# Two attention layers over a graph: two steps fewer in query halves, adding DMAs for the low halves of y, idle matmuls ahead of the first scores, and new issue orders

## The chip, the cores and the metric

The kernel runs on all 8 cores of one Trainium2 chip. Each core handles 512 of the 4096 queries by itself; nothing is exchanged between cores. The metric is the device time in microseconds (us) of the slowest core, from one launch. Lower is better.

## What is computed

Layer 0 normalizes x, takes the scores of every query with every key, squeezes them by tanh, exponentiates, multiplies by the 0/1 adjacency matrix and averages the values. Layer 1 does cosine attention against a fixed matrix y under the same adjacency.

```python
h = relu(layernorm(x))                       # x: 4096 x 128, adj: 4096 x 4096 of 0 and 1
n = norm(h)
A = exp(8 * tanh((h @ h.T / (n @ n.T)) * b / 8)) * adj
x = x + (A / rowsum(A)) @ h @ W.T + bias
h = relu(layernorm(x))
cos = (h / norm(h)) @ (y / norm(y)).T
P = softmax(cos + (1 - adj) * -1e10)
out = x + 0.5 * (P @ y) + 0.5 * h
```

## The kernel before

**Tiles.** A core holds its 512 queries as 4 tiles of 128 ("own" tiles, `x_res`), and meets the 4096 keys as 32 tiles of 128, in 8 groups `g` of 4 tiles. All of the adjacency for its queries is held in SBUF (`adj`, 1 MB a group). The work is cut into 32 steps. A full step takes 2 key tiles by all 512 queries, a half step 4 key tiles by 256 queries (half `h` 0 or 1); both make 128 x 1024 weights. Layer 0 is steps 0 to 15: six full ones, then groups 3 to 7 for h=0 and again for h=1. Layer 1 is steps 16 to 31: groups 0 to 4 for h=0 (16 to 20), the same for h=1 (21 to 25), then six full steps (26 to 31). Half steps let layer 1 begin with half 0 of the queries while half 1 is still in layer 0.

**One step.** TensorE makes the scores `S` (two PSUM buffers). ScalarE turns them into weights in one of 5 `wts` buffers (tanh and, as a second pass `exps`, exp in layer 0; exp alone in layer 1). VectorE multiplies by the adjacency (`mask`). TensorE adds `wts` times the values into `O`. This product runs either in fp32 straight from `rows` (in layer 0 for the value groups 0 to 5; in layer 1 for the steps of `F32_STEPS`) or split: `wts` is cut into a bf16 upper part and an fp16 remainder that VectorE computes (`low`), and three 16-bit matmuls a tile take the place of one fp32 matmul. A split step needs `low`; an fp32 step doesn't.

**Splitting y.** The keys of layer 1 are y transposed, as an fp16 high part and an fp16 low part: `keys[1][:, 0]` is cast by a DMA from GpSimd (`cast_yT`), `keys[1][:, 1]` is `low_yT` on VectorE, y_T minus the high part, for which SP's queue also loads y_T in fp32 into 4 slots. The values are y in rows: `split_yv` on ScalarE makes the high part and `low_yv` on VectorE the low one.

**The turn between the layers.** For each half h: `copy_att` (ScalarE) takes the finished sums from PSUM, TensorE transposes them (`turn_att`), ScalarE copies (`copy_att_T`), TensorE multiplies by W (`project`), VectorE makes the new x and its centred, rectified row (`residual` to `square_1`), GpSimd the reciprocal length (`len_1`), VectorE the query (`make_q1`), TensorE transposes it (`turn_q1`), ScalarE and VectorE split it (`split_q1`, `low_q1`). Then scores of layer 1 for that half can start.

**The opening.** Own tiles 0 and 1 come by SP's queue, 2 and 3 by ScalarE's. VectorE takes mean and variance of all four, centres two and squares two; ScalarE centres and squares the other two. GpSimd makes the reciprocal length (`inv`), then the queries are made (`make_q0`), transposed (`turn_q0`) and copied (`copy_q0`, `split_q0`), and scores(0) starts.

**Order.** Each engine runs its list in order; semaphores are the only tie between engines. The lists are written out from five tables (`TENSOR_AT`, `SCALAR_AT`, `VECTOR_AT`, `POOL_AT`, `DMA_AT`) that give each operation a beat; step i's scores, weights and mask stand at beat 8 i. A beat is only a place in the list:

```python
step_of = lambda beat: [beat // 8] if beat % 8 == 0 and 0 <= beat // 8 < NS else []
...
for beat in BEATS:
    for i in step_of(beat):
        scores(i)
...
    for h in due(TENSOR_AT["turn_q1"], beat):
        turn_q1(h)
    for i in due(TENSOR_AT["products"], beat):
        products(i)
```

Of the kernel before, what the change touches and what calls it, by code (L numbers as in the profile page):

```python
# [35 lines left out]
SPLIT_FROM = (12, 20)  # L36
F32_STEPS = (16, 17, 20, 31)
# [3 lines left out]
CAST_VALUES = ()  # L41
WARM = 4
WARM_FIRST = 0
WARM_SECOND = 0
# [6 lines left out]
    warm=[],  # L51
    turn_keys=[None, 6, 10, 22, 39, 51, 63, 72],
    turn_att=[108, 139],
    project=[118, 139],
    turn_q1=[126, 159],
    products=[25, 43, 48, 54, 54, 58, 74, 83, 94, 103, 103, 118, 124, 124, 126, 133, 157, 157, 168, 190, 200,
        206, 211, 220, 236, 239, 278, 278, 288, 291, 299, 299],
# [21 lines left out]
    low_keys=[None, None, 3, 12, 37, 44, None, None],  # L79
    low_yT=[56, 87, 92, 124, 127, 140, 168, 184],  # L80
    low_yv=[89, 89, 126, 127, 131, 189, 221, 246],
    low_q0=[-34],
    stats_x=[None, -70, -59, -56, -12, 0, 10, 12],
    mean_x=[None, -66, -55, -44, -10, 11, 11, 25],
    var_x=[-68, -60, -51, -25, -5, 12, 26, 31],
    norm_x=[None, -47, -46, -11, 5, 23, 33, 40],
    square_x=[None, -15, -12, None, None, None, 46, 49],
    low_x=[None, None, None, None, None, None, 45, 47],
    scale_x=[-42, -2, 2, 23, 42, 46, 50, 56],
    sum_y=[53, 92, None, None, None, None, None, None],  # L90
    max_y=[57, 123, 128, 135, 138, 172, 205, 212],
    low=[None, None, None, None, None, None, None, None, None, 77, 83, None, None, None, 118, 122, None, None,
        149, 165, None, 168, 182, 206, 209, 217, 229, 238, 239, 243, 244, None],
    sum_1=[91, 132],
    residual=[97, 132],
    stats_1=[97, 133],
    mean_1=[100, 133],
    square_1=[101, 135],
    max_1=[104, 136],
    make_q1=[118, 140],  # L100
    low_q1=[121, 144],
    half_1=[117, 145],
    base_1=[137, 265],
    centre_1=[100, 133],
# [29 lines left out]
def two_layers(nc, x_keys, x_own, y_keys, yT, adjT, WT, bias, b, out):  # L134
# [6 lines left out]
    GT = 4  # L141
    NG = NT // GT
# [42 lines left out]
    with ExitStack() as ctx:  # L185
# [19 lines left out]
        stats = [sb(f"stats_x{i}", [P, GT, 6], F32) for i in range(2)]  # L205
        mv = sb("mv", [P, NT, 2], F32)
# [42 lines left out]
        adj_in = [one(f"adj_in{g}") for g in range(NG)]  # L249
        yT_hi_in = [one(f"yT_hi_in{g}") for g in range(NG)]  # L250
        y_hi_in = [one(f"y_hi_in{g}") for g in range(NG)]
        (x_in_rest, const_in, w_in, rows_out, cols_ready, twos_ready, ident_ready, idle_ready, x_bias, b_ready,
         x0_shift, x0_h_act, x0_ss_act, q0_f_act, x_stats, x_mv, x_var, x_rstd, x_shift, x_h, x_h_act, x_hi, x_lo, x_ss, x_inv, x_scale, x_turned, x_keys_ready,
# [7 lines left out]
            x_in_rest const_in w_in rows_out cols_ready twos_ready ident_ready idle_ready x_bias b_ready  # L261
            x0_shift x0_h_act x0_ss_act q0_f_act x_stats x_mv x_var x_rstd x_shift x_h x_h_act x_hi x_lo x_ss x_inv x_scale x_turned x_keys_ready
# [16 lines left out]
                            else (y_hi, sum(k not in CAST_VALUES for k in range(g + 1))))  # L279

# [18 lines left out]
        def _(sp):  # L299
# [4 lines left out]
            def load_adj(g):  # L304
                sp.dma_start(adj[:, group(g), :], adjT[g]).then_inc(adj_in[g], 16)
# [809 lines left out]
```

## Time and profile before

| | us |
|---|---|
| median of 3 runs | 122.8 |
| lowest and highest of them | 121.59, 125.37 |
| the profiled execution, its own time | 121.53 |
| its span on the slowest core (cores: 118.1 to 119.9) | 119.9 |

| engine | busy us | share of the span |
|---|---|---|
| TensorE matmuls (PE) | 105.4 | 88% |
| VectorE (DVE) | 105.6 | 88% |
| ScalarE (ACT) | 91.2 | 76% |
| GpSimd (POOL) | 38.7 | 32% |

The span runs from the first to the last instruction of one core in one profiled execution; 1.6 us of that execution's own time lie outside it. Line numbers (L466) are those of the kernel before. Of the shares, none says which engine sets the time: they are averages over stages, and the stages are read one by one below.

### The profile page before, as it was taken

Reading aid. Unit: us, or ns where it says so; the run is one execution under the profiler, and the core shown is the slowest. Engines: PE = TensorE matmul, PEld = TensorE weight load, DVE = VectorE, ACT = ScalarE, POOL = GpSimd, SP = SyncE. Lnnn points to the kernel's source line nnn. Section 1 sums busy time; section 2 is a strip of 40 time slices with the busy share of each in tenths; the row PEclk is TensorE's granted clock in tenths of the full one; section 3 lists DMA queues with packets and bytes.
Section 4 is the critical chain, followed back from the end, with each engine's and each line's share of the span. In section 5 each row is a group of like instructions: output and inputs, shape, how many; then the busy total and the mean of one; then the engine's idle time right before and its main releaser. Section 6 shows DMA issues by size and latency. Waiting matters only on the chain.

```text
span 119.9 us, 3385 instructions; the slowest of 8 cores (118.1 to 119.9 us)
## 1 busy us (share of the span) xinstructions
PE 105.4 (88%) x1006; PEld 89.0 (74%) x1006; DVE 105.6 (88%) x296; ACT 91.2 (76%) x236; POOL 38.7 (32%) x50
## 2 busy tenths in 40 slices
PE   0064999999999899999998896999999999999990
PEld 0043455759999799998997884998899776859980
DVE  0479999999999895998989978899999999999952
ACT  1365979999999999999999567977997587565000
POOL 5036485325591375000028044373015063000000
PEclk9999999999999999999999999999999999999999
DMA  1899999990399999996027596000000000000002
GB/s 34 199 278 295 336 219 309 317 254 3 109 221 298 311 280 326 228 300 195 3 32 245 94 237 184 5 0 5 0 5 0 5 0 0 0 5 0 0 5 88
DMA packets 12117, 16.27 MB, mean 136 GB/s; under 512 B 707, under 2 KB 10052, under 8 KB 11076
## 3 DMA queue, kind: packets, MB, share of 16 engines
q1 hardware_dynamic: 10512, 14.62, 42.0%
q0 software_dynamic: 1152, 1.05, 6.4%
q10 hardware_dynamic: 436, 0.39, 1.0%
q8 instruction: 9, 0.15, 0.5%
q14 instruction: 8, 0.07, 0.2%
HBM read 16.84 MB, written 0.26 MB: 143 GB/s over the span
## 4 chain that ended last, share of the span: by engine, by line
PE 65%; DVE 11%; ACT 8%; issue 7%; DMA 3%; POOL 3%; DVEq 1%; ACTq 0%; POOLq 0%
PE O L466 16%; PE S L433 8%; PE S L435 8%; PE S L434 8%; PE S L423 7%; PE O L471 5%; PE O L475 5%; PE O L473 4%; DVE wts L843 3%; DMA x_res<-x_own 3%; ACT wts L637 2%; PE T L352 2%; ACT wts L630 1%; ACT wts L623 1%; POOL key_scale L1037 1%
## 5 line engine op out<-in xcount | busy, mean ns | idle before, releaser
L843 DVE TENSOR_TENSOR wts<-adj,wts 128x1024 f32<-128x1024 f32 x32 | 38.8, 1220 | 2.5 <-ACT wts L637 1.3
L466 PE MATMUL O<-rows,wts 128*128 128x129 f32 x256 | 30.9, 275 | 0.0
L466 PEld LDWEIGHTS O<-rows,wts 128*128 128x128 f32 x256 | 29.8, 191 | 0.7 <-issue 0.5
L630 ACT ACTIVATE wts<-S,key_scale 128x256 f32<-128x256 f32 (+1 forms) x52 | 23.0, 544 | 7.9 <-PE S L435 3.8
L433 PE MATMUL S<-q_T,keys 128*128 128x256 f16 (+1 forms) x96 | 27.8, 290 | 0.5 <-issue 0.4
L435 PE MATMUL S<-q_T,keys 128*128 128x256 f16 (+1 forms) x96 | 27.9, 290 | 0.0
L434 PE MATMUL S<-q_T,keys 128*128 128x256 f16 (+1 forms) x96 | 27.9, 290 | 0.0
L623 ACT ACTIVATE wts<-S,key_scale 128x256 f32<-128x256 f32 (+1 forms) x52 | 23.8, 574 | 0.6 <-PE S L423 0.6
L475 PE MATMUL O<-vals,wts_lo 128*128 128x129 f16 x128 | 22.4, 219 | 0.0
L471 PE MATMUL O<-vals,wts 128*128 128x129 f16 x128 | 22.4, 221 | 0.0
L473 PE MATMUL O<-vals,wts 128*128 128x128 f16 x128 | 22.4, 218 | 0.0
L850 DVE TENSOR_TENSOR wts_lo<-wts 128x1024 f16<-128x1024 f32 x16 | 19.3, 1219 | 0.3
L1037 POOL TENSOR_TENSOR key_scale<-sq_len,neg_half 128x4 f32<-128x4 f32 x8 | 11.3, 1412 | 23.8 <-DVE sq_len L816 23.8
L637 ACT ACTIVATE wts<-wts,shift_col 128x1024 f32<-128x1024 f32 x16 | 18.8, 1196 | 0.2
L1037 POOL TENSOR_TENSOR inv<-sq_len,neg_half 128x4 f32<-128x4 f32 x8 | 8.3, 1040 | 16.6 <-DVE squares L768 5.8
L473 PEld LDWEIGHTS O<-vals,wts 128*128 128x128 bf16 x128 | 12.6, 98 | 0.5
L471 PEld LDWEIGHTS O<-vals,wts 128*128 128x128 bf16 x128 | 12.5, 97 | 0.6
L475 PEld LDWEIGHTS O<-vals,wts_lo 128*128 128x128 f16 x128 | 12.3, 96 | 0.0
L433 PEld LDWEIGHTS S<-q_T,keys 128*128 128x128 f16 x96 | 9.4, 98 | 3.6 <-issue 1.3
L435 PEld LDWEIGHTS S<-q_T,keys 128*128 128x128 f16 x96 | 9.4, 98 | 2.8
L1037 POOL TENSOR_TENSOR rstd<-var_eps,neg_half 128x4 f32<-128x4 f32 x8 | 9.2, 1153 | 5.5 <-DVE var_eps L721 5.5
L434 PEld LDWEIGHTS S<-q_T,keys 128*128 128x128 f16 x96 | 9.4, 98 | 2.0
(93 smaller groups left out, 142.7 us busy)
## 6 DMA issues: line engine op xcount, KB each, us to landing
adj<-adjT SPq DMA_DIRECT2D x8, 1024.0 KB, 12.5
y_T<-yT SPq DMA_DIRECT2D x8, 256.0 KB, 10.1
rows<-y_keys SPq DMA_DIRECT2D x8, 256.0 KB, 6.5
rows<-x_keys SPq DMA_DIRECT2D x7, 256.0 KB, 5.9
keys<-yT POOLq DMA_DIRECT2D x8, 128.0 KB, 7.5
out<-x_res ACTq DMA_DIRECT2D x2, 128.0 KB, 1.8
x_res<-x_own SPq DMA_DIRECT2D x1, 128.0 KB, 3.4
x_res<-x_own ACTq DMA_DIRECT2D x1, 128.0 KB, 3.6
```

Of the source, the lines that this page charges most:

```text
L433: nc.tensor.matmul(o, k[:, 0, :], q[:, 0, :], start=True, stop=False)
L434: nc.tensor.matmul(o, k[:, 0, :], q[:, 1, :], start=False, stop=False)
L435: last = nc.tensor.matmul(o, k[:, 1, :], q[:, 0, :], start=False, stop=True)
L466: last = nc.tensor.matmul(o, wts[i % SLOTS][:, c], rows[:, t0 + j, 0:D + 1], start=first and j == 0 and u % HALF == 0, stop=final and j == ...
L471: nc.tensor.matmul(o, hi[:, c], v[:, 0, 0:D + 1], start=first and j == 0 and u % HALF == 0, stop=False, skip_group_check=True)
L473: nc.tensor.matmul(o[:, 0:D], hi[:, c], v[:, 1, 0:D], start=False, stop=False, skip_group_check=True)
L475: last = nc.tensor.matmul(o, lo[:, c], v[:, 0, 0:D + 1], start=False, stop=final and j == n - 1, skip_group_check=True)
L623: last = nc.scalar.activation(e[:, c], S[i % 2][:, c], ACT.Tanh, scale=key_scale[0][:, t0 + j:t0 + j + 1])
L630: last = nc.scalar.activation(e[:, c], S[i % 2][:, c], ACT.Exp, scale=key_scale[1][:, t0 + j:t0 + j + 1])
L637: nc.scalar.activation(e[:, :], e[:, :], ACT.Exp, scale=8.0, bias=shift_col[:, 0:1]).then_inc(exp_ready, 1)
L843: nc.vector.tensor_tensor(w, adj[:, t0:t0 + n, u0 * P:(u0 + un) * P], w, ALU.mult).then_inc(wts_ready, 1)
L1037: nc.gpsimd.tensor_tensor(out_, in_, neg_half[:, 0:in_.shape[1]], ALU.pow).then_inc(ready, 1)
```

## The change

- **Steps.** `SPLIT_FROM` goes from (12, 20) to (12, 16): layer 1 has groups 0 to 3 for h=0 (steps 16 to 19), the same for h=1 (20 to 23), then eight full steps (24 to 31). Eight of its steps are halves where ten were. Step 20 leaves `F32_STEPS` and becomes a split step.
- **y keys, low part.** For groups 2 to 7 `low_yT` and the fp32 load of y_T go. ScalarE writes minus the high part into the low buffer (`negate_yT`) and a DMA issued by GpSimd adds the fp32 y onto it (`add_yT`).
- **y values.** For groups 6 and 7 the high part is cast by a DMA (`cast_yv`), and the low part is made by `negate_yv` and `add_yv`. `split_yv` and `low_yv` remain for groups 0 to 5.
- **Opening.** Own tiles 0 to 2 come by SP's queue and are handled by VectorE, tile 3 by ScalarE's queue and ScalarE, which takes the mean by a sum of its own. 20 idle matmuls stand ahead of the first transposes, 10 ahead of `turn_q0`, 8 between it and scores(0).
- **Adjacency** is loaded in 16 pieces of 0.5 MB where it was 8 of 1 MB, and all loads of x go ahead of it.
- **The tables** are new.

```diff
-SPLIT_FROM = (12, 20)
-F32_STEPS = (16, 17, 20, 31)
+SPLIT_FROM = (12, 16)
+F32_STEPS = (16, 17, 31)
+ADD_KEYS = (2, 3, 4, 5, 6, 7)
+ADD_VALUES = (6, 7)
+CAST_VALUES = (6, 7)
-WARM = 4
-WARM_FIRST = 0
-WARM_SECOND = 0
+WARM = 2
+WARM_FIRST = 10
+WARM_SECOND = 5
...
-    warm=[],
+    warm=[-70, -67, -35, -7],
...
-    turn_q1=[126, 159],
+    turn_q1=[124, 156],
...
+    negate_yT=[None, None, 124, 127, 136, 146, 155, 179],
...
+    add_yT=[None, None, 97, 99, 115, 128, 132, 148],
...
-            sp.dma_start(x_res[:, 0:GT // 2, :], x_own[:, 0:GT // 2, :]).then_inc(x_in[0], 16)
+            sp.dma_start(x_res[:, 0:OWN, :], x_own[:, 0:OWN, :]).then_inc(x_in[0], 16)
...
-                    pe.wait_ge(yT_lo, g + 1)
+                    pe.wait_ge(*yT_low(g))
...
             def centre_0():
 
+                act.wait_ge(x_in_rest, 16)
+                nc.scalar.activation(squares_a[:, 0, :], x_res[:, OWN, :], ACT.Copy,
+                                     accum_out=sum_own[:, :]).then_inc(x0_sum, 1)
+                act.wait_ge(x0_sum, 1)
+                nc.scalar.activation(shift[:, OWN:GT], sum_own[:, :], ACT.Copy, scale=-1.0 / D).then_inc(x0_shift, 1)
...
+            def negate_yT(g):
+                act.wait_ge(*yT_high(g))
+                nc.scalar.activation(keys[1][:, 1, cols(g)], keys[1][:, 0, cols(g)], ACT.Copy,
+                                     scale=-1.0).then_inc(yT_minus, 1)
...
+            def add_yT(g):
+                pool.wait_ge(yT_minus, 1 + sum(k in ADD_KEYS for k in range(g)))
+                pool.dma_start(keys[1][:, 1, cols(g)], yT[g], accum_op=ALU.add).then_inc(yT_lo_in[g], 16)
```

An idle matmul is this one of `keep_warm` (from it and in a pair a call, as WARM is 2 now); it writes columns of `O` that nothing reads:

```python
nc.tensor.matmul(O[:, h, FREE:512], idle[:, 0:P], idle[:, 0:512 - FREE], start=first and n == 0,
                 stop=True, skip_group_check=True)
```

**Where instructions moved.** TensorE, the start of its list, before (L352 transposes of a group's rows, L366 spreads b and bias, L373 transposes of the own queries, L423 fp32 scores):

```order
L352 MATMUL T<-ident,rows 128x128 x4
L366 MATMUL O<-row_in,ones_row 128x129
L373 MATMUL T<-ident,q_f 128x128 x4
L423 MATMUL S<-q_T,keys 128x512 x2
L352 MATMUL T<-ident,rows 128x128 x4
```

The same place now:

```order
L509 MATMUL O<-idle 128x254 x20
L371 MATMUL T<-ident,rows 128x128 x4
L385 MATMUL O<-row_in,ones_row 128x129
L509 MATMUL O<-idle 128x254 x10
L392 MATMUL T<-ident,q_f 128x128 x4
L509 MATMUL O<-idle 128x254 x8
L442 MATMUL S<-q_T,keys 128x512 x4
L371 MATMUL T<-ident,rows 128x128 x8
```

Idle matmuls stand in three places, and scores(0) and (1) are ahead of the transposes of groups 1 and 2.

TensorE around `turn_q1(1)`, before: the products of steps 16 and 17 one behind the other (L466, weights buffers 1 and 2), the transposes (L398), then scores(20), which is of half 0, and scores(21), the first of half 1:

```order
L434 MATMUL S1<-q_T1,keys1 128x256
L435 MATMUL S1<-q_T1,keys1 128x256
L466 MATMUL O<-rows,wts1 128x129 x8
L466 MATMUL O<-rows,wts2 128x129 x8
L398 MATMUL T1<-ident,q_f 128x128 x2
L433 MATMUL S0<-q_T1,keys1 128x256
L434 MATMUL S0<-q_T1,keys1 128x256
```

Now the products of step 17 alone stand there, those of 16 one step earlier, and scores(20) behind the transposes is of half 1:

```order
L453 MATMUL S1<-q_T1,keys1 128x256
L454 MATMUL S1<-q_T1,keys1 128x256
L485 MATMUL O<-rows,wts2 128x129 x8
L417 MATMUL T1<-ident,q_f 128x128 x2
L452 MATMUL S0<-q_T1,keys1 128x256
L453 MATMUL S0<-q_T1,keys1 128x256
```

The step of half 0 that stood between `turn_q1(1)` and the first scores of half 1 is gone.

GpSimd from the reciprocal length of half 0 to that of half 1, before (L1062 is `cast_yT`):

```order
L1037 TENSOR_TENSOR q_len<-sq_len_own,neg_half 128x2
L1062 DMA keys<-yT 128x512 x2
L1037 TENSOR_TENSOR key_scale<-sq_len,neg_half 128x4 x3
L1037 TENSOR_TENSOR q_len<-sq_len_own,neg_half 128x2
L1037 TENSOR_TENSOR rstd<-var,neg_half 128x2
```

The same stretch now (L1104 `cast_yT`, L1107 `cast_yv`, L1111 `add_yT`):

```order
L1079 TENSOR_TENSOR q_len<-sq_len_own,neg_half 128x2
L1111 DMA keys<-yT 128x512 x2
L1079 TENSOR_TENSOR key_scale<-sq_len,neg_half 128x4
L1104 DMA keys<-yT 128x512 x2
L1079 TENSOR_TENSOR key_scale<-sq_len,neg_half 128x4 x2
L1111 DMA keys<-yT 128x512
L1107 DMA vals<-y_keys 128x4x128 x2
L1104 DMA keys<-yT 128x512
L1079 TENSOR_TENSOR q_len<-sq_len_own,neg_half 128x2
```

Three adding DMAs, each behind a wait for ScalarE, and five casts stand between the two `len_1` where two casts did.

## Rows read from the trace of the kernel before

**Rows 1.** Busy time by stretch of the span (columns named in the first row)

```profile
core 1: us, PE busy (x) PEld busy (x) DVE busy (x) ACT busy (x) POOL busy (x), PEclk, DMA share, GB/s
...
24.00:45.00 21.00, 20.58 (x182) 18.39 (x181) 20.36 (x78) 21.00 (x56) 10.48 (x12) 1.00 0.77 212
45.00:66.00 21.00, 20.38 (x207) 19.19 (x204) 18.62 (x42) 20.74 (x41) 5.00 (x6) 1.00 0.69 189
...
94.00:108.00 14.00, 14.00 (x149) 9.76 (x147) 13.74 (x16) 9.46 (x24) 2.85 (x2) 1.00 0.01 2
```

**Rows 2.** Timeline of the opening: start us, us, engine, line, operation

```profile
7.08 1.09 PE L352 MATMUL T<-ident,rows 128*128 128x128 f32 x4 [7.08 <-ACT rows L548]
7.87 1.03 POOL L1037 TENSOR_TENSOR inv<-sq_len,neg_half 128x4 f32<-128x4 f32 x1 [5.24 <-ACT squares_a L552]
9.88 1.09 PE L373 MATMUL T<-ident,q_f 128*128 128x128 f32 x4 [0.99 <-ACT q_f L560]
11.07 0.60 ACT L588 ACTIVATE q_T<-T 128x512 f32<-128x512 f32 x1 [1.33 <-PE T L373]
```

**Rows 3.** Chain that ended last, its first scores: start us, us, what

```profile
11.81 3.75 PE S L423 x4
...
16.09 1.72 PE S L423 x4
17.81 0.44 PE T L352 x4
```

**Rows 4.** Timeline of ScalarE and VectorE up to the first weights and mask

```profile
13.42 1.65 ACT L523 ACTIVATE rows<-rows,shift,rstd 128x128 f32<-128x128 f32 x4
15.72 1.27 ACT L623 ACTIVATE wts<-S,key_scale 128x512 f32<-128x512 f32 x2 [0.65 <-PE S L423]
...
19.40 1.22 DVE L843 TENSOR_TENSOR wts<-adj,wts 128x1024 f32<-128x1024 f32 x1
```

**Rows 5.** Timeline of ScalarE at the turn to layer 1

```profile
66.77 0.39 ACT L651 ACTIVATE q_T<-T 128x256 f16<-128x256 f32 x1 [0.73 <-PE T L398]
...
69.89 0.63 ACT L600 ACTIVATE vals<-rows 128x512 f16<-128x512 f32 x1 [1.56 <-DMA rows<-y_keys]
70.42 1.55 ACT L630 ACTIVATE wts<-S,key_scale 128x256 f32<-128x256 f32 x4
71.85 0.40 ACT L642 ACTIVATE att<-O 128x258 f32<-128x258 f32 x1
```

**Rows 6.** Chain that ended last, the start of scores(18)

```profile
74.23 0.18 PE S L433
```

**Rows 7.** Timeline of all engines around the transposes of half 1's queries

```profile
79.50 0.47 DVE L914 TENSOR_SCALAR q_f<-c,q_len 128x128 f32<-128x128 f32 x2
...
80.43 0.38 PE L398 MATMUL T<-ident,q_f 128*128 128x128 f32 x2
...
80.77 0.27 PE L433 MATMUL S<-q_T,keys 128*128 128x256 f16 x1
...
81.40 0.42 DVE L920 TENSOR_TENSOR q_T<-T,q_T 128x256 f16<-128x256 f32 x1 [0.29 <-ACT q_T L651]
```

**Rows 8.** Tile keys: landing of GpSimd's two casts of 64:67, then of all eight

```profile
DMA to landing us min/median/max: 5.6/5.6/5.6
...
DMA to landing us min/median/max: 5.6/7.5/13.2
```

**Rows 9.** Groups by line and shape: busy us, mean ns of one

```profile
L823 DVE TENSOR_TENSOR keys<-y_T,keys 128x512 f16<-128x512 f32 x8 | 5.5, 684 | 0.0
L600 ACT ACTIVATE vals<-rows 128x512 f16<-128x512 f32 x8 | 4.9, 626 | 1.6 <-DMA rows<-y_keys 1.6
```

**Rows 10.** Timeline of TensorE: an fp32 step, a split step, the next scores

```profile
91.44 1.95 PE L466 MATMUL O<-rows,wts 128*128 128x129 f32 x16
93.22 0.22 PE L471 MATMUL O<-vals,wts 128*128 128x129 f16 x1
...
94.59 0.38 PE L433 MATMUL S<-q_T,keys 128*128 128x512 f16 x1
```

More of the change, by code:

```diff
@@ L76 @@
+    split_yT=[None, None, None, None, None, None, None, None],
+    split_yv=[81, 91, 125, 131, 142, 192, None, None],
+    square_y=[None, None, 120, 127, 145, 162, 194, 196],
+    copy_att=[100, 128],
+    copy_att_T=[103, 133],
+    split_q1=[120, 154],
+    values_0=[-14],
 )
 VECTOR_AT = dict(
-    low_keys=[None, None, 3, 12, 37, 44, None, None],
-    low_yT=[56, 87, 92, 124, 127, 140, 168, 184],
-    low_yv=[89, 89, 126, 127, 131, 189, 221, 246],
+    low_keys=[None, None, -8, 15, 29, 36, None, None],
@@ L82 @@
+    low_yT=[57, 90, None, None, None, None, None, None],
+    low_yv=[90, 90, 124, 129, 141, 188, None, None],
     low_q0=[-34],
[L83 to L104, printed above, removed]
@@ new lines @@
+    max_y=[81, 112, 120, 125, 141, 168, 192, 214],
+    low=[None, None, None, None, None, None, None, None, None, 74, 82, None, None, None, 112, 121, None, None,
+        147, 157, 165, 178, 184, 184, 199, 214, 219, 234, 234, 234, 240, None],
+    sum_1=[95, 124],
+    residual=[96, 130],
+    stats_1=[96, 131],
+    mean_1=[96, 132],
+    square_1=[102, 136],
+    max_1=[107, 140],
+    make_q1=[116, 142],
+    low_q1=[120, 146],
+    half_1=[281, 281],
+    base_1=[287, 296],
+    centre_1=[96, 135],
@@ L141, in two_layers @@
     GT = 4
+    OWN = 3
     NG = NT // GT
@@ L687, in _ @@
                     split_yv(g)
+                for g in due(SCALAR_AT["negate_yT"], beat):
+                    negate_yT(g)
+                for g in due(SCALAR_AT["negate_yv"], beat):
+                    negate_yv(g)
                 for g in due(SCALAR_AT["square_y"], beat):
@@ L705, in stats_x @@
                     dve.wait_ge(x_mv, g - 1)
-                for u in range(GT):
-                    if g == 0 and u == GT // 2:
-                        dve.wait_ge(x_in_rest, 16)
+                for u in range(GT if g else OWN):
                     row = x_res[:, u, :] if g == 0 else rows[:, g * GT + u, 0:D]
@@ L714, in mean_x @@
                 dve.wait_ge(x_stats, g + 1)
-                for u in range(GT):
+                for u in range(GT if g else OWN):
                     last = nc.vector.bn_aggr(mv[:, g * GT + u, :], stats[g % 2][:, u, :])
@@ L743, in centre_0 @@
                 dve.wait_ge(x_mv, 1)
-                nc.vector.tensor_scalar(shift[:, HALF:GT], mv[:, HALF:GT, 0], -1.0, None, ALU.mult).then_inc(x0_shift, 1)
-                for t in range(HALF):
+                for t in range(OWN):
                     last = nc.vector.tensor_scalar(rows[:, t, 0:D], x_res[:, t, :], mv[:, t, 0:1], 0.0, ALU.subtract,
@@ L765, in square_x @@
                     dve.wait_ge(x_ss, g)
-                for u in range(GT if g else HALF):
+                for u in range(GT if g else OWN):
                     t = g * GT + u
@@ L836, in mask @@
                 if i < L1 and u0 == 0:
-                    dve.wait_ge(adj_in[t0 // GT], 16)
+                    for a in range(t0 * 2 // GT, (t0 + n) * 2 // GT):
+                        dve.wait_ge(adj_in[a], 16)
                 if layer == 0:
```

149 lines of the change are left out of this document (90 added, 59 removed).

## The prediction

> **What bounds the kernel now.** The shares of busy time come first, to see what they don't say: TensorE, VectorE and ScalarE all stand at 76% to 88%. So the second view is busy time by stretch, which shows two regimes [rows 1]. In layer 0 (24 to 66 us) ScalarE is the fullest: 21.00 of 21.00 us, then 20.74 of 21.00, with TensorE at 20.58 and 20.38. Three engines are nearly full there, and whoever is let go early runs into the next one. In layer 1 (94 to 108 us) TensorE is busy for 14.00 of 14.00 us, VectorE for 13.74, and ScalarE has room (9.46). The chain that ended last says the same: 65% of the span on TensorE. A microsecond taken off VectorE in layer 1 is therefore worth nothing by itself; one taken off TensorE there is worth itself.
>
> The third view is the timeline of the two places where TensorE stands still. In the opening it waits for the queries, and what it does then is slow: the four pieces of scores(0) take 3.75 us, those of the next step 1.72 us [rows 3]. That is a factor of two, the 1.2 GHz level against the 2.4 GHz level, although the column of the granted clock prints 1.00 throughout; the durations decide. Ahead of the slow scores TensorE had only short work with gaps of about 1 us [rows 2]. The other place is the turn between the layers, a chain across five engines [rows 5 to 7].
>
> **The opening.** Three terms.
>
> *Queries earlier.* The reciprocal length starts at 7.87 us, released by ScalarE's squares [rows 2]. ScalarE now has one tile of its own, whose mean it takes itself, and VectorE centres and squares three. I put the end of VectorE's three squares at 7.2 to 7.3 us, so the length 0.6 us earlier. Bounds: nothing (three of the tiles now come by one queue and may land later) and 0.8.
>
> *Fast transposes.* `turn_q0` took 1.09 us [rows 2]; four such transposes at the high clock take 0.44 us [rows 3]: 0.65 us less, if the idle matmuls have raised the clock. The first twenty lie in a wait that lasts until 7.08 us [rows 2]. Twenty-four 16-bit matmuls of 129 columns take 1.37 us [rows 10], so one of 254 columns takes 0.11 us at the high clock and 0.22 at the low one: at most 4.4 us, over before the rows are there. The ten ahead of `turn_q0` lie in the wait for the queries. The eight behind it lie in ScalarE's copy of them, 0.60 us and its latencies [rows 2]; they cost at most 0.1 us.
>
> *Fast scores.* scores(0) falls from 3.75 to 1.72 us, 2.0 us less [rows 3].
>
> So TensorE is 0.6 + 0.65 + 2.0 = 3.2 us ahead behind scores(0). That is not what layer 0 gains. The first tanh can start at 12.4 us where it was 15.72, but the 1.65 us of `rectify_x(2)` behind it wait for VectorE, whose list of statistics and norms is as long as it was and now has the statistics of group 5 and the low keys of group 2 ahead of mask(0) as well. I follow the lists with these durations: `rectify_x(2)` ends near 15.3 us, the fourth tanh near 23.0 us, and mask(0) starts at 20.2 us where it was 19.40 with 1.5 us more done before it [rows 4]. ScalarE is 1.4 us ahead, VectorE 0.7 us. ScalarE carries its lead through a layer in which it is full, as VectorE has slack later (18.62 of 21.00 us) [rows 1]. Term: **-1.4 us**, between -0.7 (VectorE's lead) and -3.2 (TensorE's).
>
> **The turn.** ScalarE waits 1.56 us for rows of y at 69.89 us before weights(16) starts at 70.42, and copies the sums of half 1 only behind that, at 71.85 [rows 5]. That `split_yv` is moved behind weights(18). In its place ScalarE now does, behind the query copy (66.77 + 0.28 us), two negates, one split and one `square_y` of 1.2 us. The trace has no negate; the nearest row is the split of the same width, 626 ns with its overlap [rows 9], 0.55 us from start to start. 67.05 + 3 x 0.55 + 1.2 = 69.9 us: **-0.5 us**, for weights(16), the copy and all that hangs on it. Bounds: 0 and -0.8.
>
> Then half 1. Before, `turn_q1(1)` starts at 80.43 us and TensorE goes on at 80.77 with scores(20), still of half 0, while ScalarE and VectorE split the new queries until 81.82 [rows 7]. Now scores(20) is itself of half 1 and stands right behind the transposes. It can't start before 81.85 where 80.77 was possible: TensorE stands still for **+1.1 us**. The queries don't come earlier in return: VectorE finishes them at 79.9 us, and TensorE was busy until 80.43 anyway; the same two scores and two fp32 products lie between `project(1)` and this point in both lists. Bounds: +0.5 and +1.5.
>
> **The tail.** Step 20 is now split: 93.22 - 91.44 = 1.78 us against 94.59 - 93.22 = 1.37 us [rows 10], **-0.4 us** on the engine that is full. Two half steps become full ones: twelve matmuls of 256 columns against six of 512, nothing.
>
> **VectorE's relief.** Six `low_yT` and two `low_yv` go, one `low` of about 1.2 us comes: 8 x 0.6 - 1.15 = 3.6 us less, nearly all in layer 1 [rows 9]. TensorE hides it; counted at nothing. It does remove the engine that would have been next, so the -0.4 can be collected. The eight negates add 4.4 us to ScalarE, two splits fewer take 1.1 us off; it has 4.5 us of room in 14 [rows 1].
>
> **The adding DMAs.** The trace has none. The nearest rows are the casting DMAs into the same tile: 5.6 us to landing in the quiet stretch, 7.5 in the middle, 13.2 at worst with the queues full [rows 8]. Where it matters: scores(18) needs the low part of group 2. Its negate ends at 67.6 us and TensorE starts scores(18) at 74.2 [rows 5, 6]; both shift, by 1.4 and 1.9 us: 66.2 + 5.6 = 71.8 against 72.3. I take 5.6, the row of the same stretch, so it costs nothing, with 0.5 us to spare; each microsecond more costs a microsecond, as the products and scores up to `turn_q1(1)` leave TensorE no gap. A landing faster than 5.6 gains nothing. GpSimd also waits inside its list: `len_1(1)`, three casts and the key scales of groups 1 to 3 now stand behind waits for `negate_yT`. The latest, that of group 4, is released at about 73.3 us, four DMAs of 0.6 us follow, and `len_1(1)` isn't ready before 76.4: covered by 0.7 us.
>
> The Trainium skill gives another price for such a transfer: "DMA: Bandwidth & Descriptors", section on the anatomy of one DMA on the GpSimd path, fits 2.0 us plus the bytes over 436 KB a microsecond. For 256 KB that would be 2.6 us (an estimate from that page), and the low keys would be there 3 us early. The casts of this trace took 5.6 us at the least [rows 8]; the measurement decides, and the page only lowers the chance of the third rival.
>
> **The rest.** The adjacency in halves and x ahead of it: mask(0) is at 20 us, nothing in layer 0 waited for it before. `base_1` of both halves now stands behind the last mask, some 1.3 us of VectorE inside the last fp32 product of 1.78 us: nothing, with 0.5 us to spare.
>
> **Sum.** -1.4 - 0.5 + 1.1 - 0.4 = -1.2 us against the profiled execution's own 121.53: 120.3 us. That execution lies at the lower end of the runs shown (121.59), 1.3 us under their median of 122.8. For a median I add half of that: **120.9 us**.
>
> **The rivals.**
>
> 1. *The opening's whole lead arrives.* If ScalarE's and VectorE's lists lose their waits as TensorE's does, -3.2 - 0.4 = -3.6 us: 117.9, as a median 118.6. For it: TensorE is on the chain for most of the span. Against it: ScalarE's 21.00 of 21.00, and the new stop at half 1.
>
> 2. *The clock doesn't hold.* The idle matmuls end about 1 us before the rows come, and there is again a gap before `turn_q0`. If the clock is at the lower level for scores(0), 2.65 us of the opening go, and with them the 1.4 us: 121.7, as a median 122.4. For it: before, three short bursts didn't raise the clock. Against it: the turn between the layers has gaps of half a microsecond and more, and the durations there stay at the high level.
>
> 3. *The adding DMAs are late* (the other side). They read what they write to, which the casts don't, and each is behind a wait of ScalarE. Landing at 9.8 us, 4.2 more than the quiet cast, gives back the -1.2 and adds 2.5 us: from there on the kernel is slower by 2%. At 13.2 us it would be 127.
>
> 4. *The change moves nothing that counts*, a lead lost at the turn: the chain of half 0's queries is as long as it was, and if products(13) to (15) wait there on VectorE, -0.4 + 1.1 is left: 122.2, as a median 122.9.
>
> **Chances.** The forecast 0.45 (119.3 to 122.2 by its bounds), rival 1 0.23, rival 2 0.10, rival 3 0.10, rival 4 0.12. A difference of 2%, 2.5 us, is about what a measurement of this kernel can tell from none. Faster by over 2% (under 120.3): rival 1 and a third of the forecast, 0.38. Slower by over 2%: rival 3 and a little more, 0.11. Within: 0.51. The range that leaves out no more than 2 in 10 goes from 118.2 to 123.6: it takes in rival 1's centre and a mild form of rival 3.
>
> **What would show it.** In the profile after: scores(0) starts at 10.5 us and takes 1.7; the fourth tanh is at 23; ScalarE stays full to the end of layer 0; weights(16) is 2 us earlier than before; TensorE waits about 1.1 us behind `turn_q1(1)` for `low_q1`, and nothing for the low keys at scores(18); from there on it is busy throughout, while VectorE has some 3 us of idle time. Wrong if scores(0) still takes 3.7 us, if TensorE waits for a landing at scores(18), or if weights(16) is not ahead.

## The result and the profile after

Four runs of each kernel were taken on one chip.

| | before | after |
|---|---|---|
| median, us | 123.12 | 124.15 |
| lowest to highest, us | 121.59 to 125.37 | 123.36 to 124.24 |
| profiled execution, own time / span of its slowest core | 121.53 / 119.9 | 124.23 / 122.6 |

The ratio of after to before is **1.014, 95% interval 1.009 to 1.020**: 1.4% slower, where 120.9 us (118.2 to 123.6) was forecast. Spans differ by 2.7 us. Every ratio here takes only a kernel's fast executions, those within 1.5% of its fastest and with no die at a lower clock, which for experiments 2, 4, 5, 9 and 10 leaves out two to four in which the clock fell on a core or two, and for the changed kernel none, though it fell in all four.

First the cores of the kernel after, span and mean granted clock, since one number for a kernel hides that they differ:

```profile
core 2: 122.4 us, clock 0.986
core 3: 118.6 us, clock 1.000
core 4: 119.2 us, clock 1.000
core 5: 122.6 us, clock 0.986
...
core 7: 121.3 us, clock 1.000
```

Five cores end at 118.6 to 120.5 us, near those of before (118.1 to 119.9). Core 7, at 121.3, waits as long as they do at one step but keeps its clock; the two at 0.986 set the time. All that follows is of core 5 unless another is named.

**The opening** answers to [rows 2, 3] (timeline of TensorE):

```profile
6.35 0.94 PE L371 MATMUL T<-ident,rows 128*128 128x128 f32 x4 [0.35 <-DVE rows L787]
...
9.22 0.63 PE L392 MATMUL T<-ident,q_f 128*128 128x128 f32 x4 [0.33 <-ACT q_f L584]
9.69 1.03 PE L509 MATMUL O<-idle 128*128 128x254 f16 x8
10.69 3.67 PE L442 MATMUL S<-q_T,keys 128*128 128x512 f32 x8
```

The eight pieces of scores(0) and (1) together take what the first four took before: for both the clock is at 2.4 GHz. The first transposes, at 6.35 us, still take 0.94. scores(0) starts at 10.69 us (forecast 10.5). ScalarE is where it was put, too (its timeline):

```profile
12.80 1.27 ACT L657 ACTIVATE wts<-S,key_scale 128x512 f32<-128x512 f32 x2 [0.60 <-PE S L442]
...
21.88 1.28 ACT L657 ACTIVATE wts<-S,key_scale 128x512 f32<-128x512 f32 x2
```

And VectorE, from its first mask to a norm of group 4:

```profile
20.48 1.21 DVE L885 TENSOR_TENSOR wts<-adj,wts 128x1024 f32<-128x1024 f32 x1
...
25.19 1.12 DVE L774 TENSOR_SCALAR rows<-rows,mv,rstd 128x128 f32<-128x128 f32 x4 [0.92 <-POOL rstd L1079]
```

The fourth tanh ends at 23.0 us (forecast 23.0) and mask(0) starts at 20.48 (forecast 20.2, [rows 4]). The last row is new: VectorE waits 0.92 us for a reciprocal of GpSimd, which got its input only behind two masks.

**Layer 0 and the tail** by stretch, against [rows 1]:

```profile
24.00:45.00 21.00, 19.98 (x178) 18.08 (x177) 19.05 (x69) 20.20 (x52) 11.22 (x10) 1.00 1.01 305
45.00:66.00 21.00, 20.51 (x210) 19.46 (x208) 19.42 (x44) 20.80 (x46) 5.15 (x5) 1.00 0.33 68
94.00:108.00 14.00, 14.00 (x165) 10.46 (x163) 13.51 (x14) 10.76 (x31) 8.39 (x6) 1.00 0.30 25
```

ScalarE, full before with 21.00 of 21.00 us in the first stretch, now has 0.8 us of idle time there and TensorE 1.0 (0.4 before): the lead turns into waits.

**The turn** answers to [rows 5, 6, 7]. ScalarE:

```profile
66.20 0.39 ACT L685 ACTIVATE q_T<-T 128x256 f16<-128x256 f32 x1
66.48 0.62 ACT L628 ACTIVATE keys<-keys 128x512 f16<-128x512 f16 x1
...
69.22 1.55 ACT L664 ACTIVATE wts<-S,key_scale 128x256 f32<-128x256 f32 x4
70.65 0.40 ACT L676 ACTIVATE att<-O 128x258 f32<-128x258 f32 x1
```

GpSimd's two adding DMAs (the row is the time GpSimd spends on issuing them):

```profile
67.65 1.90 POOL L1111 DMA_DIRECT2D keys<-yT  x2 [3.26 <-ACT keys L628]
```

The tile `keys` from 66 to 70 us, the same two:

```profile
DMA to landing us min/median/max: 6.5/6.6/6.6
```

TensorE from `project(1)` to scores(20):

```profile
72.33 0.68 PE L410 MATMUL T<-w_T,att_T 128*128 128x128 f32 x4 [0.62 <-ACT att_T L680]
74.62 0.27 PE L452 MATMUL S<-q_T,keys 128*128 128x256 f16 x1 [1.61 <-DMA keys<-yT]
...
75.91 0.42 PE L452 MATMUL S<-q_T,keys 128*128 128x256 f16 x1
...
76.55 2.98 PE L485 MATMUL O<-rows,wts 128*128 128x129 f32 x16
...
82.47 0.38 PE L417 MATMUL T<-ident,q_f 128*128 128x128 f32 x2
84.00 0.27 PE L452 MATMUL S<-q_T,keys 128*128 128x256 f16 x1 [1.15 <-DVE q_T L962]
```

Three things stand in it. scores(18) waits 1.61 us for the low keys of group 2. Shortly behind that pause the matmuls themselves get longer (0.27 us, as usual, for the first of scores(18), then 0.42; the fp32 product 2.98 where 1.95 is). And scores(20) waits 1.15 us behind the transposes, as forecast. The granted clock by stretch (third column from the end) says what the second is:

```profile
74.00:76.00 2.00, 1.38 (x10) 1.15 (x11) 1.79 (x7) 0.69 (x2) 1.75 (x3) 0.82 0.74 112
76.00:78.00 2.00, 2.00 (x11) 1.88 (x10) 1.11 (x7) 1.03 (x3) 2.00 (x4) 0.50 0.80 69
78.00:80.00 2.00, 2.00 (x17) 1.93 (x16) 0.19 (x2) 2.00 (x11) 0.23 (x1) 0.83 0.77 48
```

Half the clock, 1.2 GHz. Ahead of it TensorE had two short bursts (`turn_att(1)` and `project(1)`, 0.4 and 0.7 us) and the pause of 1.61 us. From scores(18) to `turn_q1(1)` it takes 7.85 us on cores 2 and 5, 6.19 on five of the others (6.67 on core 6, with a wait): **1.66 us**.

The slowest cores side by side, in us from one event of TensorE to the next:

| | before, core 1 | after, core 5 | difference | forecast |
|---|---|---|---|---|
| start to `turn_q1(0)` | 66.27 | 65.69 | -0.58 | -1.4 |
| to `turn_att(1)` | 6.24 | 5.61 | -0.63 | -0.5 |
| to `project(1)` | 1.04 | 1.03 | 0.0 | 0 |
| to scores(18) | 0.59 | 2.29 | +1.70 | 0 |
| to `turn_q1(1)` | 6.29 | 7.85 | +1.56 | 0 |
| to scores(20) | 0.34 | 1.53 | +1.19 | +1.1 |
| to the end of the span | 39.1 | 38.6 | -0.5 | -0.4 |
| sum | 119.9 | 122.6 | +2.7 | -1.2 |

### The profile page after: what moved, and what is told of

Same layout as the page of the kernel before. It is cut to its first block, busy times and chain, and to the rows that moved or that the text cites. A ratio compares the mean times of both kernels' runs of the same rounds, so it can differ in the third digit from the quotient of the medians.

```text
span 122.6 us, 3470 instructions; the slowest of 8 cores (118.6 to 122.6 us)
## 1 busy us (share of the span) xinstructions
PE 110.9 (90%) x1040; PEld 92.2 (75%) x1040; DVE 102.9 (84%) x291; ACT 94.1 (77%) x238; POOL 51.6 (42%) x60
## 4 chain that ended last, share of the span: by engine, by line
PE 47%; DVE 18%; ACT 13%; issue 10%; DMA 8%; POOL 2%; DVEq 1%; ACTq 0%; POOLq 0%
PE O L485 11%; PE S L452 7%; ACT wts L657 7%; PE S L454 7%; PE S L453 7%; DMA keys<-yT 5%; PE O L490 5%; PE O L494 5%; PE O L492 5%; DVE stats_x L746 4%; ACT wts L671 4%; DVE rows L774 3%; DVE wts L885 3%; DMA x_res<-x_own 2%; POOL rstd L1079 2%
## 5 line engine op out<-in xcount | busy, mean ns | idle before, releaser
L664 ACT ACTIVATE wts<-S,key_scale 128x256 f32<-128x256 f32 (+1 forms) x48 | 22.4, 556 | 11.4 <-PE S L454 10.1
L452 PE MATMUL S<-q_T,keys 128*128 128x256 f16 (+1 forms) x92 | 27.5, 299 | 3.4 <-DMA keys<-yT 1.6
L454 PE MATMUL S<-q_T,keys 128*128 128x256 f16 (+1 forms) x92 | 27.5, 299 | 0.0
L453 PE MATMUL S<-q_T,keys 128*128 128x256 f16 (+1 forms) x92 | 27.5, 299 | 0.0
L657 ACT ACTIVATE wts<-S,key_scale 128x256 f32<-128x256 f32 (+1 forms) x52 | 23.3, 543 | 0.6 <-PE S L442 0.6
L494 PE MATMUL O<-vals,wts_lo 128*128 128x129 f16 x136 | 23.8, 220 | 0.0
L490 PE MATMUL O<-vals,wts 128*128 128x129 f16 x136 | 23.8, 221 | 0.0
L492 PE MATMUL O<-vals,wts 128*128 128x128 f16 x136 | 23.8, 218 | 0.0
L892 DVE TENSOR_TENSOR wts_lo<-wts 128x1024 f16<-128x1024 f32 x17 | 20.5, 1221 | 0.5
L1079 POOL TENSOR_TENSOR key_scale<-sq_len,neg_half 128x4 f32<-128x4 f32 x8 | 13.3, 1660 | 14.5 <-DVE sq_len L857 14.5
L1079 POOL TENSOR_TENSOR inv<-sq_len,neg_half 128x4 f32<-128x4 f32 x8 | 9.7, 1222 | 10.5 <-DVE squares L809 10.5
L452 PEld LDWEIGHTS S<-q_T,keys 128*128 128x128 f16 x92 | 9.0, 98 | 6.7 <-issue 4.3
L492 PEld LDWEIGHTS O<-vals,wts 128*128 128x128 bf16 x136 | 13.4, 99 | 0.6
L490 PEld LDWEIGHTS O<-vals,wts 128*128 128x128 bf16 x136 | 13.3, 97 | 0.6
L454 PEld LDWEIGHTS S<-q_T,keys 128*128 128x128 f16 x92 | 9.1, 99 | 3.3
L453 PEld LDWEIGHTS S<-q_T,keys 128*128 128x128 f16 x92 | 9.1, 99 | 2.3
```

Source lines behind the costliest of these rows:

```text
L452: nc.tensor.matmul(o, k[:, 0, :], q[:, 0, :], start=True, stop=False)
L453: nc.tensor.matmul(o, k[:, 0, :], q[:, 1, :], start=False, stop=False)
L454: last = nc.tensor.matmul(o, k[:, 1, :], q[:, 0, :], start=False, stop=True)
L490: nc.tensor.matmul(o, hi[:, c], v[:, 0, 0:D + 1], start=first and j == 0 and u % HALF == 0, stop=False, skip_group_check=True)
L492: nc.tensor.matmul(o[:, 0:D], hi[:, c], v[:, 1, 0:D], start=False, stop=False, skip_group_check=True)
L494: last = nc.tensor.matmul(o, lo[:, c], v[:, 0, 0:D + 1], start=False, stop=final and j == n - 1, skip_group_check=True)
```

## The experiments

Ratios are to the kernel before on the same chip; each kernel stood in 4 to 13 runs. The changed kernel's own is 1.014. Experiments 1 to 4 each change one thing in it.

**1. Keep TensorE busy in the pause.**

```diff
-    warm=[-70, -67, -35, -7],
+    warm=[-70, -67, -35, -7, 143, 143, 143, 143, 143, 143],
```

> The changed kernel with 12 more idle matmuls (1.3 us at the high clock) between project(1) and scores(18), where TensorE stood still for 1.0 to 2.3 us. Theory A (the pause lets the clock fall, on the cores where it is long): no core shows a mean granted clock of 0.986 any more, the cores that took 7.9 us from scores(18) to turn_q1(1) take 6.2, scores(18) itself starts when it did where the landing was late and up to 0.7 us later where it was early; the slowest core is 1 to 1.5 us shorter, the time about 123. Rival (the clock falls for another reason than this pause): one or two cores of each execution stay at 0.986 and 7.9 us, and the time is 124.2 or more.

Measured: 122.48 us, ratio **0.998 (0.995 to 1.002)**. Core 0, timeline of TensorE:

```profile
73.04 1.46 PE L509 MATMUL O<-idle 128*128 128x254 f16 x12
74.34 0.27 PE L452 MATMUL S<-q_T,keys 128*128 128x256 f16 x1
```

scores(18) comes 1.8 to 2.0 us behind `project(1)` on every core, later than on four of the eight in the changed kernel: the idle matmuls stand in the way where the keys are there. Yet from scores(18) to `turn_q1(1)` all eight cores now take 6.2 us, and one execution of ten has a core under 0.99, where all four of the changed kernel had one or two. The ratio falls by 1.6%, 1.9 us: that part was the clock, not the wait that let it fall.

**2. Casting DMAs in place of the adding ones** (`accum_op=ALU.add` dropped in `add_yT` and `add_yv`; the low parts of y then hold y itself).

```diff
-                pool.dma_start(keys[1][:, 1, cols(g)], yT[g], accum_op=ALU.add).then_inc(yT_lo_in[g], 16)
+                pool.dma_start(keys[1][:, 1, cols(g)], yT[g]).then_inc(yT_lo_in[g], 16)
...
-                pool.dma_start(vals[1][:, 1, group(g), 0:D], y_keys[g], accum_op=ALU.add).then_inc(y_lo_in[g], 16)
+                pool.dma_start(vals[1][:, 1, group(g), 0:D], y_keys[g]).then_inc(y_lo_in[g], 16)
```

> The changed kernel with its eight adding DMAs made casting ones that only write (the low halves of y are then wrong, as the addition is left out); same bytes, waits and places. Theory A (adding is what makes them slow, as it reads its destination): group 2 lands in 5.6 us where it took 6.5, scores(18) starts 0.9 us earlier on the late cores, the time falls by about 1 us or, if the clock then holds, by 2. Rival B (they are late by their place: behind ScalarE's negate and GpSimd's list): landing stays at 6.5, scores(18) too, time 124.2.

Measured: 122.55 us, ratio 0.993 (0.987 to 0.998). On core 0 GpSimd's issue of one takes 0.53 to 0.60 us where an adding one took 0.85 to 1.03:

```profile
67.72 0.58 POOL L1111 DMA_DIRECT2D keys<-yT  x1 [3.25 <-ACT keys L628]
68.77 0.53 POOL L1111 DMA_DIRECT2D keys<-yT  x1 [0.46 <-issue]
```

Their landing, core 0:

```profile
DMA to landing us min/median/max: 5.8/6.1/6.4
```

From the start of the issue the first two land after 4.3 to 6.4 us over the cores, 5.2 on the mean of the cores' medians; the two adding ones of the changed kernel after 4.5 to 6.7, mean 6.0 (5.8 in the profiles of the fourth and the ninth experiment). Three cores still wait for them, 0.84 to 1.35 us, where six did, and the clock fell on none in the profile. So both theories have a part: the addition costs 0.6 to 0.8 us on the mean (by one profile of the casts), 0.3 of it in the issue, and the rest of the lateness is there with an ordinary transfer too, in a chain that starts at the turn. The ratio is 2.1% lower, 2.6 us, as theory A has it where the clock then holds. It held in six of the ten executions, so part of this is how often it falls.

**3. Low keys of groups 2 and 3 on VectorE again**, as before the change: scores(18) needs no adding DMA (`negate_yT` and `add_yT` of the two groups leave their tables as well).

```diff
-ADD_KEYS = (2, 3, 4, 5, 6, 7)
+ADD_KEYS = (4, 5, 6, 7)
...
-    low_yT=[57, 90, None, None, None, None, None, None],
+    low_yT=[57, 90, 92, 124, None, None, None, None],
...
-    yT=[45, 118, None, None, None, None, None, None],
+    yT=[45, 118, 119, 120, None, None, None, None],
```

> The changed kernel with the low keys of groups 2 and 3 made by VectorE again (their y_T loads and low_yT back, their negates and adding DMAs gone); groups 4 to 7 still by adding DMAs. Theory A (the adding DMA of group 2 is what costs the middle): scores(18) starts 0.6 us behind project(1) on all cores, no core at 0.986, turn_q1(1) near 78.9 us on all cores, the slowest core 119.5 to 120.5, the time 121 to 122. Rival (the time is lost elsewhere, as with the halves): 123.5 or more.

Measured: 122.21 us, ratio **0.995 (0.991 to 0.998)**. scores(18) follows `project(1)` by 0.55 to 0.60 us on all cores, and no core of any of ten executions is under 0.99. What TensorE still waits for from 72 to 84 us (engine, line, releaser, sum, times, longest), core 0:

```profile
PE S L452 <- DVE q_T L962: 1.2, 1, 1.2
PE T L410 <- ACT att_T L680: 0.6, 1, 0.6
PE T L417 <- DVE q_f L956: 0.3, 1, 0.3
```

The wait for the landing is gone and the 1.2 us at scores(20) are there alone. Wait and clock go together, with one edit. `turn_q1(1)` comes at 79.4 to 80.5 us, later than expected: TensorE waits 0.3 us there, and `turn_q1(0)` is 0.5 us later on the mean of the cores than in the changed kernel (65.99 us, 65.48), which was not taken apart.

**4. Ten half steps again** in the changed kernel, to take away the stall at scores(20).

```diff
-SPLIT_FROM = (12, 16)
+SPLIT_FROM = (12, 20)
```

> The changed kernel with ten steps of layer 1 in halves again, all else as changed. Theory A (scores(20) waits for the split of the queries of half 1): from turn_q1(1) to the next scores 0.3 us where it was 1.53 on all eight cores, the time 1.1 to 1.2 us lower, about 123.0. Rival (the wait only moves to the next use of half 1, or is covered by slack elsewhere): under 0.5 us gained, 123.7 or more. The wait at scores(18) and the fall of the clock stay in both.

Measured: 122.99 us, ratio 0.999 (0.993 to 1.004). `turn_q1(1)` to scores(20) is 0.21 to 0.39 us on the eight cores where it was 1.53 to 1.57: the stall belongs to the eight halves. The wait at scores(18) stays, on six cores of the profile, and the fall, on one (core 4, 0.986, 7.74 us from scores(18) to `turn_q1(1)`, 121.4 us against 117.8 to 119.1), and on one or more in every run. The two losses are independent. The ratio falls by 1.5%, 1.9 us, where the stall accounts for 1.2, as the slowest spans do (122.6 to 121.4); the rest was not taken apart.

**5. The kernel before with the idle matmuls alone.**

```diff
-WARM = 4
-WARM_FIRST = 0
-WARM_SECOND = 0
+WARM = 2
+WARM_FIRST = 10
+WARM_SECOND = 5
...
-    warm=[],
+    warm=[-70, -67, -35, -7],
```

> The kernel before with the opening's idle matmuls alone (20, 10 and 8, at the same places), all tables and steps as before. Theory A (the lists of VectorE and ScalarE pass a lead of TensorE on only in part): the first scores take 1.7 us where they took 3.75 and start 0.5 us earlier, but turn_q1(0), at 65.8 us on the mean core, moves by 0.3 to 0.8 us, and the time by as much, ratio 0.994 to 0.998. Rival (TensorE's lead arrives whole): turn_q1(0) at 63.3, ratio 0.98.

Measured: 120.92 us, ratio **0.985 (0.981 to 0.989)**, more than expected. The first scores take 1.95 us where they took 3.75 [rows 3] (core 1):

```profile
11.34 1.95 PE L423 MATMUL S<-q_T,keys 128*128 128x512 f32 x4
```

`turn_q1(0)` is 0.55 us earlier on the mean of the cores and the span of the slowest 0.7 us shorter. The ratio says 1.8 us; that the profiled execution of before was 1.3 us under its median accounts for most of the difference, as well as one can tell.

The clock doesn't rise on every core, though. Core 0 of the same profile, its slowest (119.2 us):

```profile
8.58 2.30 PE L488 MATMUL O<-idle 128*128 128x254 f16 x10
10.68 1.06 PE L373 MATMUL T<-ident,q_f 128*128 128x128 f32 x4
11.53 1.90 PE L488 MATMUL O<-idle 128*128 128x254 f16 x8
13.22 2.16 PE L423 MATMUL S<-q_T,keys 128*128 128x512 f32 x4
```

Here the clock had not risen, the idle matmuls took twice as long (core 1: 1.26 and 1.03 us), and standing ahead of the real ones they held scores(0) back to 13.22 us; `turn_q1(0)` came at 66.23 us, 65.24 being the mean. One core of eight shows this in the profiles of experiments 1, 2, 4, 5 and 10, with scores(0) at 11.8 to 13.2 us where the others have 10.2 to 11.3. The forecast priced the last eight at 0.1 us at most.

**6. Edits 3 and 4 together.**

> The changed kernel with ten halves again and the low keys of groups 2 and 3 by VectorE, both together. Theory A (the wait at the turn, the clock that falls in it and the wait for the split queries are separate costs): scores(18) 0.6 us behind project(1), 0.3 us from turn_q1(1) to scores(20), no core at 0.986, the slowest core 119.3 to 119.7; 1.0 to 1.2 us below the kernel with the low keys alone (122.2), about 121.1, ratio 0.985. Rival (VectorE, which then has two more pieces and finishes the queries late, sets the time): 121.8 or more.

Measured: 121.19 us, ratio 0.988 (0.982 to 0.994), cores 118.6 to 119.4. What of the change is left is the opening, the new order and the adding DMAs of groups 4 to 7. Against the third experiment (0.995) ten halves are worth 0.6%, 0.75 us. From `turn_q1(1)` to scores(20) it takes 0.55 to 0.65 us where it took 1.56, and from there to the end 0.1 us more. Both kernels wait 0.3 us for q_f at `turn_q1(1)`.

**7. In addition `var_x(4)` before the first masks.** GpSimd's late reciprocal is due to this place in the list: the kernel before has it at beat -5, the changed one at 3.

```diff
-    var_x=[-70, -57, -39, -29, 3, 12, 15, 30],
+    var_x=[-70, -57, -39, -29, -14, 12, 15, 30],
```

> The kernel of e6_halves_and_low with one more move: var_x(4) from beat 3 to beat -14 in VectorE's list, so that GpSimd has the reciprocal deviation of group 4 before VectorE asks for it (it waited 0.92 us for it at 25.2 us). Theory A (layer 0's lead is lost in VectorE's own waits of the new order): turn_q1(0) 0.4 to 0.9 us earlier, the time 0.4 to 0.9 us lower. Rival (ScalarE is full in layer 0 and has lost nothing there): under 0.3 us.

Measured: **120.44 us, ratio 0.983 (0.977 to 0.989)**, the fastest of the study; cores 117.8 to 118.8. `turn_q1(0)` is at 64.97 us on the mean of the cores, 65.80 without the edit. The interval overlaps with that of the fifth kernel, 0.981 to 0.989: that all the rest of the change, at its best here, gains anything over the idle matmuls alone is not shown.

**8. The sixth kernel without any idle matmul.**

```diff
-WARM = 2
+WARM = 0
```

> The kernel of e6_halves_and_low without any idle matmul. Theory A (the new order can use half of what the fast clock gives): scores(0) and (1) take 3.5 + 1.8 us again, turn_q1(0) 0.7 to 1.4 us later, the time 0.7 to 1.4 us higher. Rival B (layer 0 is set by ScalarE's and VectorE's lists): under 0.4 us. Rival C (TensorE's whole 2.6 us arrive): 2 us or more.

Measured: 122.53 us, ratio 0.999 (0.995 to 1.003): 1.34 us more than with them. The opening, core 0, without them (timeline of TensorE):

```profile
9.60 1.09 PE L392 MATMUL T<-ident,q_f 128*128 128x128 f32 x4 [1.05 <-ACT q_f L584]
11.53 6.50 PE L442 MATMUL S<-q_T,keys 128*128 128x512 f32 x8 [0.84 <-ACT q_T L612]
```

And with them, the sixth kernel:

```profile
8.84 0.63 PE L392 MATMUL T<-ident,q_f 128*128 128x128 f32 x4 [0.64 <-ACT q_f L584]
...
10.30 3.67 PE L442 MATMUL S<-q_T,keys 128*128 128x512 f32 x8
```

They save 0.46 us on the transposes and 2.8 on scores(0) and (1) together (2.3 on the mean of the cores). TensorE is through with the two 2.8 us earlier on the mean, `turn_q1(0)` comes 1.3 us earlier: of what TensorE gains, a little under half reaches the end.

**9. The changed kernel with edit 7 alone.**

> The changed kernel with one edit: var_x(4) stands at beat -14 on VectorE instead of beat 3. Theory A (the lead of the opening is lost at this place: GpSimd's rstd of group 4 comes late and VectorE's norms wait for it): turn_q1(0) comes 0.7 us earlier on the mean of the cores (64.8 where it was 65.5), and all behind it with it, the low part of group 2 too, as its negate and its adding DMA hang on the same turn; the time falls by 0.7 us, a ratio to the kernel before of about 1.008 where it was 1.014. Theory B (the gain seen with low keys 2 and 3 on VectorE was possible only since nothing waited for an adding DMA there): turn_q1(0) is earlier but scores(18) is not, and the ratio stays at 1.012 to 1.016.

Measured: 122.85 us, ratio 0.999 (0.995 to 1.003). `turn_q1(0)` is at 64.77 us on the mean, 65.48 in the changed kernel: the 0.7 us of the first theory. VectorE, core 5, no longer waits:

```profile
24.74 1.11 DVE L774 TENSOR_SCALAR rows<-rows,mv,rstd 128x128 f32<-128x128 f32 x4
```

scores(18) is earlier with it (74.15 us where it was 74.62 on the same core), so the second theory falls. The ratio falls by 1.5% where the profile shows 0.7 us, 0.6% (the slowest spans: 122.6 and 121.9). Some of the rest is probably chance in how often the clock falls: 8 of 12 executions have such a core, where 4 of 4 had. This was not taken apart.

**10. The fifth kernel with step 20 split.**

```diff
-F32_STEPS = (16, 17, 20, 31)
+F32_STEPS = (16, 17, 31)
...
-        149, 165, None, 168, 182, 206, 209, 217, 229, 238, 239, 243, 244, None],
+        149, 165, 166, 168, 182, 206, 209, 217, 229, 238, 239, 243, 244, None],
```

> The kernel before with the idle matmuls of the opening, and step 20 split, its remainder low(20) right behind the mask of step 19 to 20 on VectorE. With the idle matmuls alone the ratio was 0.985 (120.9 us). Theory A (TensorE sets the end in layer 1, a split step is 0.4 us shorter): 0.4 us less, a ratio of 0.982, and step 20 takes 1.37 us where it took 1.78. Theory B (VectorE, at 13.74 of 14 us there, is the next bound: the split step adds a remainder of 1.2 us to it, and without the adding DMAs nothing is taken off it): TensorE waits for remainders behind step 20, the time stays or rises by up to 0.8 us, a ratio of 0.985 to 0.992.

Measured: 122.58 us, ratio 0.993 (0.987 to 0.998), where the fifth gave 0.985. (The edit also has the idle matmuls of the fifth.) In the profile two of its cores, 0 and 3, were already late at `turn_q1(0)` or `turn_att(1)` (by 1 to 2 us), and the clock fell on both: on core 3 in the opening, among the idle matmuls, on core 0 at the turn. What came ahead of it there (ScalarE's row, then TensorE's):

```profile
70.91 0.63 ACT L600 ACTIVATE vals<-rows 128x512 f16<-128x512 f32 x1 [2.74 <-DMA rows<-y_keys]
...
73.53 0.41 PE L382 MATMUL T<-ident,att 128*128 128x128 f32 x2 [1.64 <-ACT att L642]
...
75.19 0.42 PE L433 MATMUL S<-q_T,keys 128*128 128x256 f16 x1
```

This kernel has no adding DMA. Rows of y came late, TensorE paused for 1.64 us, and then its matmuls took 0.42 us. Neither bears on the split step, which is read from the rest: scores(20) to the end takes 39.71 to 39.83 us on all eight cores here and 39.08 to 39.16 in the fifth. The stretch from 90 to 104 us in the fifth kernel, core 1:

```profile
90.00:104.00 14.00, 14.00 (x164) 11.14 (x162) 13.78 (x16) 9.01 (x25) 2.94 (x3) 1.00 0.01 2
```

The same stretch here:

```profile
90.00:104.00 14.00, 13.09 (x161) 9.92 (x159) 14.00 (x16) 8.38 (x23) 8.70 (x3) 1.00 0.00 1
```

And what TensorE waited for, 85 to 104 us:

```profile
PE O L471 <- DVE wts_lo L850: 0.9, 1, 0.9
```

VectorE is full and TensorE waits 0.9 us for a remainder: the split step that saves TensorE 0.4 us costs 0.67 (39.75 us against 39.08 on core 1) where VectorE hasn't been relieved. That is the second theory, and it gives the adding DMAs their worth: in the changed kernel, with them, the same split pays (38.6 us to the end where it was 39.1; 38.6 to 38.9 in the fourth experiment, with ten half steps as before).

## Why the prediction was wrong

The sum was -1.2 us and the spans show +2.7. Of the 3.9 us between them:

- **The adding DMAs: "it costs nothing, with 0.5 us to spare".** This step failed; it is where the result got the wrong sign. scores(18) could have started at about 72.9 us and waited for the landing until 74.62: 1.7 us. I had issue at 66.2 plus 5.6 us, 71.8. It was 67.65 plus 7.0. Of the 2.8 us, 0.9 is that the negate ended at 67.10 where 66.2 was forecast, nearly all of it lead that didn't reach the turn; 0.55 the time from there to GpSimd's start, which I had at nothing; 1.0 the landing, 6.6 us for 5.6; and 0.4 the time from landing to the first use. The nearest row [rows 8] was a fair price, but I took the lowest of its spread, and a bare one: on core 6 and core 7 of the kernel before the same two casts took up to 6.1 and 6.5 us. The sentence on an adding DMA's reading what it writes stood in rival 3 alone; the second experiment puts 0.6 to 0.8 us on it. The Trainium skill's page "DMA: Bandwidth & Descriptors" (section on the anatomy of one DMA on the GpSimd path), by which such a transfer was estimated at 2.6 us, lies further off: the eight cores show medians of 5.1 to 6.6 us for the adding ones.
- **The clock at the turn: not in the prediction**, +1.66 us. The rival on the clock looked only at the opening, and "the durations there stay at the high level" was used for the turn as well. That was read off a kernel in which the pauses there were half a microsecond. The landing made 1.6 us of one of them. I had priced the late landing at "each microsecond more costs a microsecond"; on the two slowest cores it cost nearly two. By that price rival 3 turned slower by 2% at a landing of 9.8 us, and in truth the kernel is 1.4% slower at 7.0. So rival 3's mechanism, with a smaller delay and with the clock's fall that it didn't have, made most of the miss; it had a chance of 0.10.
- **The opening: -1.4 us, as "ScalarE carries its lead".** Up to 23 us the numbers held. It was then lost within 2 us: `var_x(4)` stands at beat 3, GpSimd's reciprocal follows it, and VectorE waits 0.92 us. The seventh and ninth experiments give back 0.75 us with this one number of the table; the eighth shows the matmuls themselves to be worth 1.3 us. With that number `turn_q1(0)` is 1.0 us ahead of the kernel before on the mean (64.77 us, 65.76). So most of the carrying was possible, and the term of the sum was mis-sized (-0.58 measured on the slowest cores, -0.3 on the mean). I had followed the lists to mask(0), and stopped there.
- **The turn: -0.5 us for weights(16).** On core 1 it held (6.24 us to 5.61). But on six cores of the kernel before, the same stretch had 5.6 us already. The wait for rows of y was 1.56 and 1.59 us on cores 1 and 3 [rows 5], at most 0.95 on the others, where it cost nothing. The term was right for the slowest core of one execution, not for the kernel; that it held there is luck.
- **The stall at scores(20), +1.1 us:** 1.19 more, on all cores; the fourth experiment takes it away with the two steps.
- **The tail, -0.4 us:** -0.5. That VectorE's relief lets the -0.4 be collected held too, as the tenth experiment shows; that it gains nothing by itself was not tried.
- "The queries don't come earlier in return", TensorE being busy until then anyway: with landing and clock mended (third, sixth, seventh kernels) TensorE waits 0.3 us for q_f at `turn_q1(1)`, and q_f for GpSimd's length. That small wait was not in the forecast.

What stays open: why the clock fell on cores 2 and 5 with pauses of 1.29 and 1.61 us behind `project(1)`, and not on cores 1 and 7 with 1.32 and 1.66. The experiments show that filling the pause or taking its cause away ends the fall, not what decides between cores.

## What to carry to other kernels

A wait of TensorE is priced twice: by its length, and by what the clock does afterwards. Where a new wait could join gaps that are there already, add the durations of the next steps at half the clock to the upper bound, and look at every core, since the slowest sets the time. Idle matmuls ahead of real ones are priced at half the clock too, as they may meet it. A transfer's price is the whole way from its releaser over the issue to the first use, and belongs at the middle of its spread. A lead is followed until it arrives, beyond the first full engine; and a term read from a wait is looked up on the other cores first.

## What the runs showed of the hardware

- Idle matmuls work in both places: ahead of the first scores they halve them (3.75 us to 1.95), on all but one core in five of the ten profiles that have them, where they ran at half the clock and held scores(0) back by 1 to 2 us; and in a pause at the turn they keep the clock, even where they delay the work behind them (0.998 where it was 1.014).
- The column of the granted clock printed 1.00 in the opening, where durations were double [rows 3], and 0.50 at the turn. The durations agree with 0.50 there (0.42 us for a matmul of 256 columns, or 0.21 each from start to start, where it is 0.11 else). On core 0 of the fifth kernel it printed 1.00 from 8 to 12 us, with durations doubled.
- A DMA of GpSimd that adds takes GpSimd 0.85 to 1.03 us to issue (core 0), one that casts 0.53 to 0.60. The two at the turn land after 4.5 to 6.7 us when they add (mean of the cores' medians 6.0) and 4.3 to 6.4 when they cast (5.2, the same as the two casts of the kernel before, which take 3.1 to 6.5).
- The clock can fall behind a pause at the turn whatever made the pause: 1.61 us for an adding DMA (0.42 us a matmul where it was 0.27), 1.64 us for late rows of y in a kernel without one.
